# Causal masks of the second attention: from added mask matmuls on PE to a masked maximum on DVE and a select on POOL, with the values between the second and third score tile

## The chip, the cores and the metric

One NeuronCore of a Trainium2 chip runs the whole kernel. The metric is the time of the device in microseconds (us). Engines are named as the profile names them: PE (matrix engine; PEld are its weight loads), DVE (vector), ACT (scalar, with exp), POOL (GpSimd), SP (queue of DMAs). Each runs its own list of instructions in order; semaphores order them against one another.

## What is computed

A network of two layers on x of 2 x 1024 x 128 (float32): an attention without a mask with 8 heads, a routed feed-forward, the second attention, and a feed-forward with experts chosen by the first row. The change is in the second attention: 16 heads of width 8, causal.

```python
def _L1_attn_ref(x, w_qkv, w_out):
    ...
    H = N_HEADS
    dh = D // H
    scale = dh ** (-0.5)
    qkv = x @ w_qkv
    q, k, v = jnp.split(qkv, 3, axis=-1)
    ...
    q = _apply_rope(q, cos, sin)
    k = _apply_rope(k, cos, sin)
    scores = jnp.einsum('bhqd,bhkd->bhqk', q, k) * scale
    causal = jnp.tril(jnp.ones((S, S), dtype=bool))
    scores = jnp.where(causal, scores, jnp.finfo(scores.dtype).min)
    attn = jax.nn.softmax(scores, axis=-1)
    out = jnp.einsum('bhqk,bhkd->bhqd', attn, v)
    out = out.transpose(0, 2, 1, 3).reshape(B, S, D)
    return out @ w_out
```

## The kernel before

The second attention works in 8 units (`U1`): a unit is one batch entry and four heads (`HG`, index `r`). Two things are done for each unit.

**Maxima.** The largest causal score of each query is needed before any exp. For it PE makes score tiles with queries on the partitions (`scores_max1`), and DVE reduces each along its columns (`maximum1`). There are 40 such pieces a unit (`MX1`, 10 for each head), in two banks of PSUM (`MAX1_BANKS`): piece n waits for DVE's reduction of piece n-2 (`max1_done`). 24 pieces lie on the diagonal; four a half are made of two tiles (128 and 384 columns), so a unit has 32 diagonal tiles and 16 others. In a diagonal tile the last 128 columns need the mask.

**Scores, exps, values.** A unit has ten steps k (`ST1`, `K1`): a step is one 128-row tile of keys, or two, against up to 512 queries, for four heads. In a step PE makes four score tiles with the keys on the partitions (`scores1`, r = 0 to 3) into four banks, ACT takes two banks at a time through exp into `pt` (`exps1`, two instructions a step), and PE multiplies `pt` with the values (`values1`), one step behind: in step k stand the values of step k-1, and those of step 9 at the unit's end. Steps 0, 1, 2 (first half of the queries) and 7, 8, 9 (second half) are diagonal. Steps 1 and 8 hold two key tiles with 384 and 128 queries; 2 and 9 hold 256 queries. The first 128 queries of each diagonal key tile need the mask. So a unit has eight diagonal blocks of 128 keys x 4 heads x 128 queries.

The maxima of unit u+1 are made during the steps of unit u: five pieces in each of steps 0 to 7 (`MX1_STEP`), in slots `piece(k, n)`. Besides, PE transposes queries and keys of later units (`turn_stack`, steps 0, 1, 6, 7; ACT copies them, keys in four copies), contexts (steps 2 and 5) and the maxima (`turn_max1`, steps 8 and 9). The next unit's scores wait for ACT's copy of the latter (`m1_rows`). POOL stages queries, keys and values (`stage`). The last unit has no pieces. The maxima of unit 0 are made ahead of all, beside the last of the first layer's work (`mix`, `front_stats` and so on).

Both masks are matmuls with an identity of bf16 and a tile with -3e38 above the diagonal, added to the scores in PSUM: one for each diagonal tile in `scores_max1`, and `masks1` behind the scores of a diagonal step. Every engine writes out units 0, 1, 6 and 7 and loops over the four between.

```python
                for k in range(K1):
                    scores1(u, pp, 0, k, first)
                    scores1(u, pp, 1, k, first)
                    piece(k, 0)
                    scores1(u, pp, 2, k, first)
                    scores1(u, pp, 3, k, first)
                    piece(k, 1)
                    masks1(k)
                    piece(k, 2)
                    if k:
                        values1(u, pp, k - 1, first)
                    for n in range(3, max(MX1_STEP)):
                        piece(k, n)
```

## Time and profile before

| what | value |
|---|---|
| runs | 1005.47, 1004.99, 1002.1 us; median 1004.99 |
| profiled execution, its own time | 1005.47 us |
| its span, first to last instruction | 1003.5 us |
| PE, PE weight loads | 861.0 us (86%), 512.8 us (51%) |
| DVE, ACT, POOL | 622.5 us (62%), 498.1 us (50%), 310.7 us (31%) |
| second attention, score steps | from 633.9 to 951.6 us |
| mean granted clock of PE | 0.913 |

Busy times are of one profiled execution. In the timelines each row is a run of like instructions on one engine: start, length until the last one's end, and in brackets the idle time before it with what released it. Matmuls are pipelined, so their lengths overlap: the time that one holds PE is read from start to start.

### The profile page before, as it was taken

What the parts mean: (1) busy time and instruction counts of PE and PEld (TensorE: products, weight loads), DVE (VectorE), ACT (ScalarE), POOL (GpSimd) and SP (SyncE); (2) the same over time, 40 slices, a digit from 0 to 9 for tenths busy, and PEclk for the clock granted to TensorE, in tenths of its full rate; (3) what the DMA queues carried; (4) which work ended last, traced back from release to release, by engine and by line L of the source; (5) the groups of instructions that cost most, each with busy time, mean ns of one, the idle gap of its engine ahead of it and who ended that gap; (6) DMA issues with size and microseconds to landing.
All of it is one profiled execution on the core that took longest, in us unless ns stands there. A gap on an engine that the chain in (4) does not pass through costs nothing.

```text
span 1003.5 us, 15045 instructions
## 1 busy us (share of the span) xinstructions
PE 861.0 (86%) x5146; PEld 512.8 (51%) x5146; DVE 622.5 (62%) x1316; ACT 498.1 (50%) x843; POOL 310.7 (31%) x318
## 2 busy tenths in 40 slices
PE   6889898898998986699999445799999999999858
PEld 2454344443443334369988323555656556555445
DVE  5877778877887417663356499467475575754051
ACT  3325454554544653326656301566657656575642
POOL 3406555564654673461060660101201011000000
PEclk9869899998998996799999657799999999999969
DMA  9300000000000000021231200000000000000001
GB/s 326 121 0 2 1 1 2 1 1 0 1 1 0 2 1 0 29 74 57 61 104 30 87 16 1 1 1 1 1 1 1 1 0 0 0 1 1 1 1 43
DMA packets 22634, 24.38 MB, mean 24 GB/s; under 512 B 3591, under 2 KB 20105, under 8 KB 22314
## 3 DMA queue, kind: packets, MB, share of 16 engines
q1 hardware_dynamic: 19896, 17.90, 5.4%
q0 software_dynamic: 2048, 4.20, 1.4%
q10 hardware_dynamic: 626, 1.43, 0.4%
q8 instruction: 40, 0.66, 0.3%
q14 instruction: 24, 0.20, 0.1%
HBM read 14.34 MB, written 9.18 MB: 23 GB/s over the span
## 4 chain that ended last, share of the span: by engine, by line
PE 67%; DVE 22%; ACT 5%; issue 5%; DMA 1%; POOL 1%; DVEq 0%; ACTq 0%; SPq 0%; POOLq 0%
PE ps L1320 8%; PE ps L996 7%; PE ps L1004 6%; PE ps L973 6%; PE ps L1372 6%; DVE mx_part L1998 5%; PE ps L1346 4%; PE ps L1012 3%; PE ps L1263 3%; ACT rounded L594 2%; DVE mx_part L1603 2%; DVE cT L1633 2%; PE ps L962 2%; ACT pt L823 2%; PE ps L1174 2%
## 5 line engine op out<-in xcount | busy, mean ns | idle before, releaser
L651 ACT ACTIVATE pt<-ps 128x512 f32<-128x512 f32 x256 | 140.2, 596 | 129.8 <-PE ps L996 128.7
L1603 DVE TENSOR_REDUCE mx_part<-ps 128x1 f32<-128x512 f32 x256 | 163.0, 685 | 54.5 <-PE ps L973 52.6
L823 ACT ACTIVATE pt<-ps 128x1024 f32<-128x1024 f32 (+1 forms) x160 | 142.7, 938 | 86.8 <-PE ps L1346 45.7
L1998 DVE TENSOR_REDUCE mx_part<-ps 128x1 f32<-128x512 f32 (+3 forms) x256 | 138.8, 585 | 36.9 <-PE ps L1324 23.8
L1320 PE MATMUL ps<-rounded 128*128 128x512 f32 (+3 forms) x384 | 143.3, 426 | 12.3 <-DVE mx_part L1998 4.5
L973 PE MATMUL ps<-rounded 98*128 98x512 f32 x256 | 113.2, 462 | 24.0 <-DVE mx_part L1603 23.5
L996 PE MATMUL ps<-rounded 100*128 100x512 f32 x256 | 123.6, 495 | 6.5 <-ACT pt L651 4.0
L594 ACT ACTIVATE rounded<-ps 32x512 fp32r<-32x512 f32 (+2 forms) x134 | 79.6, 594 | 79.7 <-PE ps L1299 32.3
L1320 PEld LDWEIGHTS ps<-rounded 128*128 128x128 f32 x384 | 73.8, 204 | 76.1 <-DVE mx_part L1998 49.4
L1346 PE MATMUL ps<-rounded 128*128 128x512 f32 (+3 forms) x384 | 104.2, 371 | 8.9 <-ACT pt L823 7.2
L1998 DVE TENSOR_REDUCE mx<-ps 128x1 f32<-128x128 f32 (+3 forms) x128 | 57.1, 487 | 83.5 <-PE ps L1324 82.1
L486 POOL TENSOR_TENSOR xnT<-pt 128x512 f32<-128x512 f32 x64 | 80.6, 1280 | 82.3 <-ACT pt L651 82.3
L486 POOL TENSOR_TENSOR xn<-pt 128x512 f32<-128x512 f32 x64 | 80.5, 1286 | 79.4 <-ACT pt L651 79.4
L996 PEld LDWEIGHTS ps<-rounded 100*128 100x128 f32 x256 | 49.9, 198 | 76.0 <-ACT pt L651 42.1
L973 PEld LDWEIGHTS ps<-rounded 98*128 98x128 f32 x256 | 53.2, 210 | 53.0 <-DVE rounded L1596 27.4
L1372 PE MATMUL ps<-pt,v_cur 128*9 128x512 f32 (+3 forms) x768 | 76.9, 488 | 0.1
L1004 PE MATMUL ps<-pt,ckv 128*32 128x512 f32 x512 | 74.0, 652 | 0.9 <-ACT pt L651 0.9
L1346 PEld LDWEIGHTS ps<-rounded 128*128 128x128 f32 x384 | 60.7, 191 | 24.1 <-ACT pt L823 17.0
L558 POOL COPY v_cur<-early 128x288 f32 (+1 forms) x8 | 3.4, 426 | 221.3 <-PE ps L1372 221.3
L1964 DVE TENSOR_TENSOR pt<-ps,pt 128x352 f32<-128x352 f32 x46 | 24.0, 523 | 52.2 <-ACT pt L769 52.1
L594 ACT ACTIVATE pt<-ps 128x128 f32<-128x128 f32 (+2 forms) x96 | 37.6, 393 | 25.6 <-PE ps L1255 14.5
L1324 PE MATMUL ps<-mask_qk,identb 128*128 128x128 bf16 x256 | 50.0, 238 | 0.0
(249 smaller groups left out, 1280.3 us busy)
## 6 DMA issues: line engine op xcount, KB each, us to landing
wm<-in_wm SPq DMA_DIRECT2D x1, 4896.0 KB, 15.3
kstage<-to_experts SPq DMA_DIRECT2D x10, 256.0 KB, 3.2
of_experts<-pt SPq DMA_DIRECT2D x10, 256.0 KB, 2.4
to_experts<-kstage SPq DMA_DIRECT2D x4, 512.0 KB, 4.1
wm<-in_experts SPq DMA_DIRECT2D x1, 1028.0 KB
x<-in_x SPq DMA_DIRECT2D x4, 256.0 KB, 5.9
out<-x SPq DMA_DIRECT2D x4, 256.0 KB, 2.3
to_experts<-kstage SPq DMA_DIRECT2D x2, 448.0 KB, 4.5
```

The costliest lines, as they stand in the source:

```text
L486: nc.gpsimd.tensor_tensor(pair_sum[j % 2][i], pt0(0, i), pt0(1, i), ALU.add).then_inc(pair_add, 1)
L594: return nc.scalar.activation(dst, src, ACT.Copy)
L651: nc.scalar.activation(pt0(k, i), ps[:, ST0_BANKS[i % 2], :], ACT.Exp, scale=SCALE0).then_inc(exp_done, 1)
L823: nc.scalar.activation(pt[:, 4 * (t % 2) + 2 * g:4 * (t % 2) + 2 * g + 2, 0:w], ps[:, ST1_BANKS[2 * g]:ST1_BANKS[2 * g] + 2, 0:w], ACT.Exp ...
L973: mm(ps[:, max_bank(u, n), :], cq[0:NZ, b * S + j * P:b * S + (j + 1) * P], key_stack[u % 2][0:NZ, h, c * CH:(c + 1) * CH], start=True, st ...
L996: mm(ps[:, ST0_BANKS[i % 2], :], key_stack[pp][0:NZM, h, k * P:(k + 1) * P], query_stack[pp][0:NZM, h, c * CH:(c + 1) * CH], start=True, s ...
L1004: ins = mm(ps[ctx_rows(pp, i), CTX_BANK, :], ckv[:, k, u // UH, :], pt0(k, i), start=(k == 0), stop=(k == TS - 1))
L1320: ins = mm(bank[:, o:o + w], query_stack1[pp][:, i * P:(i + 1) * P], key_stack1[pp][:, r, c * CH:c * CH + w], start=(o == 0), stop=not diag)
L1346: ins = mm(ps[:, ST1_BANKS[r], o:o + w], key_stack1[pp][:, r, j * P:(j + 1) * P], query_stack1[pp][:, q0:q0 + w], start=(o == 0), stop=not ...
L1372: ins = mm(ps[RS * r:RS * r + DH + 1, CTX_BANK, CH - w:CH], v_cur[pp][:, j, r, :], pt[:, 4 * (t % 2) + r, o:o + w], start=(j == 0), stop=( ...
L1603: v.tensor_reduce(mx_part[u % 2][:, o:o + 1], ps[:, max_bank(u, n), :], AX_X, ALU.max).then_inc(max_done, 1)
L1998: v.tensor_reduce(dst, ps[:, banks[s % len(banks)], o:o + w], AX_X, ALU.max).then_inc(max1_done, 1)
```

## The change

Mask matmuls go: `masks1` and the `mask_qk` loop in `scores_max1` are taken out. In their place DVE's maximum of a diagonal tile adds a float32 tile `later` of 128x512 (zeros, and -3e38 above the diagonal in the last 128 columns) in the same operation (`tensor_tensor_reduce`, in place in PSUM), and POOL sets the masked weights in `pt` to zero after exp (`affine_select`, one for each diagonal block). The values of a diagonal step wait for the select (`masked1`), which waits for both exps of the step. POOL's staging for unit u+2 now stands after the selects of steps 0 to 2 of unit u. In each step PE's order becomes score, piece, score, piece, values of the step before, score, piece, score, piece, piece. The loops are written out on all engines. One load (64 KB less, 256 KB more) changes.

```diff
@@ -553,11 +556,21 @@ pool
+            def mask(u, k):
+                if DIAG1[k]:
+                    pool.wait_ge(exp1_done, u * (2 * K1) + (2 * k + 2))
+                for o, w in DIAG1[k]:
+                    block = pt[:, 4 * (k % 2):4 * (k % 2) + HG, o:o + P]
+                    nc.gpsimd.affine_select(block, block, [[0, HG], [1, P]], ALU.is_ge, 0.0, base=0,
+                                            channel_multiplier=-1).then_inc(masked1, 1)
...
-            with pool.Fori(1, U1 // 2) as i:
-                for pp in range(2):
-                    stage(i * 2 + pp, pp, True)
+            for u in range(U1):
+                for k in range(K1_FIRST):
+                    mask(u, k)
+                if u and u + 1 < U1:
+                    stage_values(u + 1, 1 - u % 2)
+                if u + 2 < U1:
+                    if u == 0:
+                        pool.wait_ge(rope_step, 2 * NCH)
+                        pool.wait_ge(v_out, NT)
+                    stage(u + 2, u % 2)
+                for k in range(K1_FIRST, K1):
+                    mask(u, k)
@@ -1314,15 +1331,9 @@ pe, scores_max1
-                             key_stack1[pp][:, r, c * CH:c * CH + w], start=(o == 0), stop=not diag)
-                if diag:
-                    for i, o, w in parts:
-                        ins = mm(bank[:, o + w - P:o + w], identb[:], mask_qk[:], start=False,
-                                 stop=(o == parts[-1][1]))
+                             key_stack1[pp][:, r, c * CH:c * CH + w], start=(o == 0), stop=(o == parts[-1][1]))
@@ -1341,24 +1352,11 @@ pe, masks1 and values1
-                for r in range(HG):
-                    for j, o, w in parts:
-                        ins = mm(ps[:, ST1_BANKS[r], o:o + P], identb[:], mask_kq[:], start=False,
-                                 stop=(o == parts[-1][1]))
-                    if r % 2:
-                        ins.then_inc(st1_mm, 1)
...
-                pe.wait_ge(exp1_done, u * (2 * K1) + (2 * t + 2))
+                if DIAG1[t]:
+                    pe.wait_ge(masked1, u * NDIAG1 + DIAG1_UPTO[t])
+                else:
+                    pe.wait_ge(exp1_done, u * (2 * K1) + (2 * t + 2))
@@ -1387,17 +1388,12 @@ pe, unit1
-                    scores1(u, pp, 0, k, first)
-                    scores1(u, pp, 1, k, first)
-                    piece(k, 0)
-                    scores1(u, pp, 2, k, first)
-                    scores1(u, pp, 3, k, first)
-                    piece(k, 1)
-                    masks1(k)
-                    piece(k, 2)
-                    if k:
-                        values1(u, pp, k - 1, first)
-                    for n in range(3, max(MX1_STEP)):
+                    for r in range(HG):
+                        scores1(u, pp, r, k, first)
+                        piece(k, r)
+                        if k and r == 1:
+                            values1(u, pp, k - 1, first)
+                    for n in range(HG, max(MX1_STEP)):
@@ -1995,7 +1986,12 @@ dve, maximum1
-                    v.tensor_reduce(dst, ps[:, banks[s % len(banks)], o:o + w], AX_X, ALU.max).then_inc(max1_done, 1)
+                    tile = ps[:, banks[s % len(banks)], o:o + w]
+                    if c == i // TC:
+                        v.tensor_tensor_reduce(tile, tile, later[:, CH - w:CH], 1.0, NEG, ALU.add, ALU.max,
+                                               dst).then_inc(max1_done, 1)
+                    else:
+                        v.tensor_reduce(dst, tile, AX_X, ALU.max).then_inc(max1_done, 1)
@@ -1432,13 +1428,8 @@ pe (alike on act, dve)
-            with pe.Fori(1, U1 // 2 - 1) as i:
-                unit1(i * 2, 0)
-                unit1(i * 2 + 1, 1)
+            for u in range(U1):
+                unit1(u, u % 2, first=(u == 0), s=(u + 1 < U1), t=(u + 2 < U1))
```

Three places show what this moves. The first is PE in step 1 of unit 0, from its third score tile on. Rows with 128x384 and 128x128 out of L1346 are the two parts of a score tile, L1320 a piece of the maxima, L1372 the values. Before:

```order
L1346 MATMUL ps<-rounded 128x384 [waits exp1_done]
L1346 MATMUL ps<-rounded 128x128
L1346 MATMUL ps<-rounded 128x384
L1346 MATMUL ps<-rounded 128x128
L1320 MATMUL ps<-rounded 128x256 [waits max1_done]
L1324 MATMUL ps<-mask_qk,identb 128x128
L1358 MATMUL ps<-mask_kq,identb 128x128 x8
L1320 MATMUL ps<-rounded 128x256 [waits max1_done]
L1324 MATMUL ps<-mask_qk,identb 128x128
L1372 MATMUL ps<-pt,v_cur 9x512 [waits exp1_done,v_copied]
L1372 MATMUL ps<-pt,v_cur 9x512 x3
L1320 MATMUL ps<-rounded 128x512 [waits max1_done]
```

The same step now, from the first piece on; scores are L1356, pieces L1335, values L1373. The values wait for POOL's `masked1`:

```order
L1335 MATMUL ps<-rounded 128x256 [waits max1_done]
L1356 MATMUL ps<-rounded 128x384
L1356 MATMUL ps<-rounded 128x128
L1335 MATMUL ps<-rounded 128x256 [waits max1_done]
L1373 MATMUL ps<-pt,v_cur 9x512 [waits masked1,v_copied]
L1373 MATMUL ps<-pt,v_cur 9x512 x3
L1356 MATMUL ps<-rounded 128x384 [waits exp1_done]
L1356 MATMUL ps<-rounded 128x128
L1335 MATMUL ps<-rounded 128x256 [waits max1_done]
L1356 MATMUL ps<-rounded 128x384
L1356 MATMUL ps<-rounded 128x128
L1335 MATMUL ps<-rounded 128x512 [waits max1_done] x2
```

The mask rows (L1324, L1358) are gone, and the values moved ahead of the third and fourth score tile of their step; two pieces and two scores that stood ahead of them stand behind.

The second is DVE at the start of the maxima of a unit: four pieces of two tiles, before (register instructions are of the loop):

```order
L1994 ISA
L1998 TENSOR_REDUCE mx<-ps 128x1 [waits s1_mm]
L1998 TENSOR_REDUCE mx<-ps 128x1
L1994 REGISTER_ALU
L1998 TENSOR_REDUCE mx<-ps 128x1 [waits s1_mm]
L1998 TENSOR_REDUCE mx<-ps 128x1
L1994 REGISTER_ALU
L1998 TENSOR_REDUCE mx<-ps 128x1 [waits s1_mm]
```

and now, where each tile has two instructions, of which the second writes 128x1:

```order
L1991 ISA ps,mx<-ps,later 128x128 [waits s1_mm]
L1991 ISA mx 128x1
L1991 ISA ps,mx<-ps,later 128x384
L1991 ISA mx 128x1
L1991 ISA ps,mx<-ps,later 128x128 [waits s1_mm]
L1991 ISA mx 128x1
L1991 ISA ps,mx<-ps,later 128x384
L1991 ISA mx 128x1
```

The reduction of each diagonal tile became a pair.

The third is POOL now, from behind the staging in one middle unit to the staging in the next. The rows are the selects of steps 7, 8 (two) and 9 of the unit, then of steps 0, 1 (two) and 2 of the next, then the copy of values and the first copy of the staging. Before, POOL had no instruction between two stagings but the copy of values.

```order
L572 AFFINE_SELECT pt<-pt 128x4x128 [waits exp1_done] x2
L572 AFFINE_SELECT pt<-pt 128x4x128
L572 AFFINE_SELECT pt<-pt 128x4x128 [waits exp1_done] x3
L572 AFFINE_SELECT pt<-pt 128x4x128
L572 AFFINE_SELECT pt<-pt 128x4x128 [waits exp1_done]
L563 COPY v_cur<-early 128x288 [waits pv1_mm]
L550 COPY xn<-big 128x256 [waits staged,m1_turn]
```

Eight selects a unit came in, in front of the staging as well as behind it.

## Rows read from the trace of the kernel before

**Rows 1.** Stretches: us, busy us of each engine (instructions), PE clock, DMA.

```profile
718.00:759.50 41.50, 39.37 (x296) 23.48 (x292) 25.94 (x55) 26.09 (x36) 5.06 (x10) 1.00 0.01 2
```

**Rows 2.** Waits from 677 to 922 us: us, times, longest.

```profile
PEld ps L1320 <- DVE mx_part L1998: 41.1, 69, 1.0
```

**Rows 3.** DVE timeline, step 0 of the unit that starts at 719.73.

```profile
721.85 2.62 DVE L1998 TENSOR_REDUCE mx<-ps 128x1 f32<-128x128 f32 x7 [0.18 <-PE ps L1324]
725.00 0.42 DVE L1998 TENSOR_REDUCE mx<-ps 128x1 f32<-128x256 f32 x1 [0.54 <-PE ps L1324]
```

**Rows 4.** PE timeline of the same unit, steps 1 and 5.

```profile
725.61 0.61 PE L1358 MATMUL ps<-mask_kq,identb 128*128 128x128 bf16 x8
726.03 0.36 PE L1320 MATMUL ps<-rounded 128*128 128x256 f32 x1
...
727.38 0.49 PE L1320 MATMUL ps<-rounded 128*128 128x512 f32 x1
...
727.75 0.48 PE L1320 MATMUL ps<-rounded 128*128 128x512 f32 x1
...
738.56 1.04 PE L1372 MATMUL ps<-pt,v_cur 128*9 128x512 f32 x8
739.54 0.73 PE L1320 MATMUL ps<-rounded 128*128 128x512 f32 x2
```

**Rows 5.** ACT timeline, end of the unit.

```profile
753.69 2.39 ACT L594 ACTIVATE rounded<-ps 32x512 fp32r<-32x512 f32 x4 [0.62 <-PE ps L1299]
756.11 1.94 ACT L823 ACTIVATE pt<-ps 128x1024 f32<-128x1024 f32 x2
...
758.85 1.08 ACT L823 ACTIVATE pt<-ps 128x512 f32<-128x512 f32 x2 [0.31 <-PE ps L1358]
```

**Rows 6.** PE timeline, first row of the unit and its end.

```profile
719.73 0.73 PE L1346 MATMUL ps<-rounded 128*128 128x512 f32 x2 [0.22 <-ACT rounded L594]
...
757.19 0.51 PE L1346 MATMUL ps<-rounded 128*128 128x256 f32 x2 [0.47 <-ACT pt L823]
...
760.22 0.62 PE L1372 MATMUL ps<-pt,v_cur 128*9 128x256 f32 x8
761.06 0.73 PE L1346 MATMUL ps<-rounded 128*128 128x512 f32 x2 [0.22 <-ACT rounded L594]
```

**Rows 7.** Groups by line and shape, POOL: count, busy us, mean ns, idle.

```profile
L486 POOL TENSOR_TENSOR xnT<-pt 128x512 f32<-128x512 f32 x64 | 80.6, 1280 | 82.3 <-ACT pt L651 82.3
...
L464 POOL TENSOR_SCALAR xn<-x,mv,lnv 128x128 f32<-128x128 f32 x8 | 6.3, 789 | 1.7 <-DVE lnv L1551 1.7
...
L547 POOL COPY xn<-big 128x256 f32 x12 | 4.8, 400 | 38.7 <-PE ps L1333 37.2 <-POOL kstage L555 1.0 <-issue 0.5
...
L558 POOL COPY v_cur<-early 128x288 f32 x6 | 2.6, 426 | 221.3 <-PE ps L1372 221.3
...
L575 POOL MEMSET kstage<- 128x1024 f32 x1 | 1.0, 977 | 0.0
```

**Rows 8.** Groups by line and shape, DVE.

```profile
L1998 DVE TENSOR_REDUCE mx_part<-ps 128x1 f32<-128x512 f32 x160 | 103.7, 686 | 21.1 <-PE ps L1320 12.6 <-PE ps L1324 8.2
...
L1596 DVE TENSOR_TENSOR rounded<-ps,rounded 33x512 fp32r<-33x512 f32 x32 | 22.2, 695 | 12.1 <-ACT rounded L594 11.6
...
L1532 DVE BATCH_NORM_AGGREGATE mv<-stats 128x2 f32<-128x6 f32 x32 | 5.0, 169 | 0.0
```

**Rows 9.** PE timeline of the last unit: steps 4 and 7 begin.

```profile
934.56 0.73 PE L1346 MATMUL ps<-rounded 128*128 128x512 f32 x2
...
941.93 1.40 PE L1346 MATMUL ps<-rounded 128*128 128x512 f32 x4
```

**Rows 10.** DVE timeline, maxima of unit 0.

```profile
584.26 4.43 DVE L1904 COPY norm<-stats 128x4 f32<-128x4 f32 x1
```

**Rows 11.** POOL timeline, the same time.

```profile
583.35 3.54 POOL L574 MEMSET rounded<- 128x4096 f32 x1
```

More of the change, by code:

```diff
@@ L93 @@
 K1_FIRST = [c for c, _ in ST1].index(1)
+DIAG1 = [[(o, w) for j, o, w in parts if j >= c * TC] for c, parts in ST1]
+DIAG1_UPTO = [sum(map(len, DIAG1[:k + 1])) for k in range(K1)]
+NDIAG1 = DIAG1_UPTO[-1]
 MX0_FIRST = [(h, j, c) for c in range(QH) for j in range(TS) for h in range(HP)]
@@ L200, in build @@
         identb = sb("identb", [P, P], BF16)
-        mask_qk = sb("mask_qk", [P, P], BF16)
-        mask_kq = sb("mask_kq", [P, P], BF16)
+        later = sb("later", [P, CH])
         ones = sb("ones", [P, P])
@@ L387, in _ @@
                 sp.dma_start(x[:, c * TC:(c + 1) * TC, :], xd[c]).then_inc(x_in[c], 16)
-            loads = [(identb, "identb"), (gw, "gw"), (tri, "tri"), (mask_qk, "mask_qk"),
+            loads = [(identb, "identb"), (gw, "gw"), (tri, "tri"), (later, "later"),
                      (prefix, "prefix"), (kcount, "kcount"), (block_no, "block_no")]
@@ L393, in _ @@
             sp.dma_start(wm[:], d["wm"]).then_inc(wm_in, 16)
[L394 removed]
+            loads = [(wqkv, "wqkv"), (wout, "wout"), (cos, "cos"), (sin, "sin"),
                      (wr, "wr"), (br, "br"), (ecount, "ecount")]
@@ L555, in stage, with stage_values @@
                     nc.gpsimd.tensor_tensor(lo, raw, hi_a.bitcast(F32), ALU.subtract).then_inc(staged, 1)
-                if wait:
+            def stage_values(u, pp):
+                if u >= 2:
                     pool.wait_ge(pv1_mm, u * K1 - K1)
@@ L569, in _ @@
             pool.wait_ge(v_ones, 1)
-            stage(0, 0, False)
+            stage(0, 0)
+            stage_values(0, 0)
             gather(1)
@@ L1343, in scores1 @@
                 for j, o, w in parts:
-                    diag = j >= c * TC
                     q0 = (c + 1) * CH - w
                     ins = mm(ps[:, ST1_BANKS[r], o:o + w], key_stack1[pp][:, r, j * P:(j + 1) * P],
-                             query_stack1[pp][:, q0:q0 + w], start=(o == 0), stop=not diag)
-                if not diag and r % 2:
+                             query_stack1[pp][:, q0:q0 + w], start=(o == 0), stop=(o == parts[-1][1]))
+                if r % 2:
                     ins.then_inc(st1_mm, 1)
-            def masks1(t):
-                c, parts = ST1[t]
-                if parts[0][0] < c * TC:
-                    return
-                for r in range(HG):
-                    for j, o, w in parts:
-                        ins = mm(ps[:, ST1_BANKS[r], o:o + P], identb[:], mask_kq[:], start=False,
-                                 stop=(o == parts[-1][1]))
-                    if r % 2:
-                        ins.then_inc(st1_mm, 1)
             def values1(u, pp, t, first):
@@ L1434, in _ @@
             turn_stack(1, 1, 1, (stacked, 5))
-            unit1(0, 0, first=True)
-            unit1(1, 1)
-            with pe.Fori(1, U1 // 2 - 1) as i:
-                unit1(i * 2, 0)
-                unit1(i * 2 + 1, 1)
-            unit1(U1 - 2, 0, t=False)
-            unit1(U1 - 1, 1, s=False, t=False)
+            for u in range(U1):
+                unit1(u, u % 2, first=(u == 0), s=(u + 1 < U1), t=(u + 2 < U1))
             turn_context1(U1 - 1, 1, (ctx1_out, 4 * U1 - 2))
@@ L2049, in _ @@
             split_max1(0, 0)
-            unit1(0, 0, first=True)
-            unit1(1, 1)
-            with dve.Fori(1, U1 // 2 - 1) as i:
-                unit1(i * 2, 0)
-                unit1(i * 2 + 1, 1)
-            unit1(U1 - 2, 0)
-            unit1(U1 - 1, 1, s=False)
+            for u in range(U1):
+                unit1(u, u % 2, first=(u == 0), s=(u + 1 < U1))
             contexts_out1(U1 - 1, 1)
```

27 lines of the change are left out of this document (9 added, 18 removed).

## The prediction

> **What bounds the kernel now.** I cut the second attention out by the stretches view and then read one middle unit in the timelines, engine by engine. A unit is 41.33 us from its first score matmul to that of the next (719.73 to 761.06) [rows 6]. In that stretch PE is busy 39.4 of 41.5 us, DVE 25.9, ACT 26.1, POOL 5.1, at full clock [rows 1]. PE looks like the bound, but the chain has three parts. In steps 0 to 7 PE also issues the maxima pieces of the next unit into two banks, and DVE must drain each: the weight loads of pieces waited 41.1 us for DVE over the six middle units, 6.9 us a unit [rows 2], and in step 0 DVE runs seven reductions without a gap [rows 3]. In steps 1 and 7 PE paces itself. At the unit's end ACT paces: four key copies of 2.39 us together, then both exps of step 8, to 758.05, then step 9 [rows 5], while PE waits between its scores [rows 6]. POOL is idle but for 5 us.
>
> **The parts, with two unknowns: M, one affine_select of 128x(4x128), and a, one accumulator read behind a masked maximum.**
>
> *Masks leave PE.* Eight masks of scores-for-values hold PE from 725.61 to 726.03, 0.42 us [rows 4]: 32 a unit are 1.7 us. A masked 512 tile takes 0.37 us to the next (727.38 to 727.75); unmasked, two take 0.73 with a last of 0.49, so 0.24 [rows 4]: 0.13 for each of 8. For the 24 narrower masks I estimate 0.05, as their weight loads overlap. Together 3.9 us a unit. It only comes back where PE paces: step 1 (0.42 + 3 x 0.05 + 2 x 0.13 = 0.8) and step 7 (0.21 + 0.05 + 4 x 0.13 = 0.8). In steps 0, 2, 5 and 6 the pieces wait for DVE; steps 8 and 9 are counted below. The values' new place lets DVE run dry once, for about 0.2. I take -1.4.
>
> *Masks on DVE.* The 32 masked tiles a unit keep one streaming operation each: a reduction of 512 from PSUM takes 686 ns, a two-input operation with one input in PSUM and 512 columns 695 [rows 8]. So I take it that the masked maximum streams as the reduction did. But the order shows a second instruction behind each, writing 128x1. Its cost: below by nothing (if it overlaps), above by the smallest DVE operation on 128 partitions, 0.17 us [rows 8]; I take a = 0.10, as it streams nothing. Sixteen of the 32 lie in steps 0 and 6, where the narrow tiles come and DVE paces; the rest fit gaps like the 0.54 us at 725.00 [rows 3]. So +16a = +1.6. VectorE: DVE Perf Modes of the Trainium skill, section "Two Vector instructions with no wait between them", says an operation that writes out its accumulator is two instructions; the order agrees, and no run yet shows its price.
>
> *Masks on POOL.* Values of a diagonal step now wait for both exps, and then for one select, or two in steps 1 and 8, in order on POOL. What is M? A copy of 256 takes 0.40 and of 288 0.426, so 0.8 ns a column and 0.61 for 512; memset of 1024 takes 0.98, half of it 0.49; a two-input operation on 512 takes 1.28 [rows 7]. Select has one input, like the copy, but computes a comparison too, so M = 0.8, ends 0.5 and 1.28. The 128x128 tensor_scalar at 0.79 us (6 ns a column) [rows 7] says that it can be far slower. GPSIMD Engine Reference of the Trainium skill, section "Performance pitfalls for Q7 kernels", gives 2.03 cycles an element for compare-and-select bodies, 1.03 if unrolled. At 1.2 GHz, with the copy's 0.19 us of start, that would make M 1.06 or 0.63, and the sum below, which moves by 43 us for each us of M, 1050 or 1031.
>
> The end of a unit: before, from the end of step 8's exps (758.05) to the next unit's scores (761.06) is 3.0 us [rows 5, 6]. After, one thing waits for the next: two selects (2M), values of step 8 (0.98, as 738.56 to 739.54 [rows 4]), two scores of step 9 (0.5 [rows 6]), its second exp (0.54, half of 1.08 [rows 5]), a select (M), the last values (0.62 [rows 6]) and some six hand-overs of 0.06: 3.0 + 3M. So the end grows by 3M = +2.4. Behind the waiting values stand scores 2 and 3 of step 9, so ACT waits too.
>
> Step 2: the values of step 1 wait for two selects. Between the last score of step 1 and them PE still issues two pieces, a transpose group, two scores and two pieces, with one wait for DVE, some 2.1 us; the second exp takes 1.0 with 0.25 to start it. The slack is about 0.85, so 2M - 0.85 = +0.75. The single selects of steps 0, 2 and 7 fit the slack. POOL's stage (5 us) now comes after step 2, and its output is first read in step 6, some 12 us later: nothing.
>
> A unit: -1.4 + 1.6 + 2.4 + 0.75 = +3.35; seven units (0 to 6): +23.5.
>
> *The last unit* has no pieces, so nothing hides anything. Before, steps 4 to 6 take 7.37 us (934.56 to 941.93 [rows 9]), 2.46 a step. With values between the scores the chain of a step is values 0.98, two scores 0.73 [rows 4], one exp 1.0 [rows 5], hand-overs 0.15: 2.86. Ten steps: +4.0, less about 2 of masks gone from PE, +1.8 to +2; and all eight selects, 8M = 6.4. So +8.2.
>
> *Before the first unit*, DVE is the chain, with 32 masked tiles of unit 0. The first 16 come before a copy that took 4.43 us because POOL was in memsets of 3.54 and more at the time [rows 10, 11]; it ends when they do, so 16a vanish there. The other 16 count: +1.6. SBUF — State Buffer of the Trainium skill, section "SBUF: two separate sides", says the pair shared by DVE and GpSimd is an exclusive lock, for DVE operations in a two-port mode or with two SBUF inputs; the long copy agrees. The masked maximum reads one input from PSUM, so by that rule selects don't block it.
>
> *The rest* I cost at nothing: loops written out drop a few register instructions that engines issue ahead of their waits, and the wider load of `later` has its first reader more than 500 us after it. If the first were uncovered, it would be a gain of some tenths of a us a unit; if the second, the time of 192 KB more on one queue.
>
> Sum: 1005.47 + 23.5 + 8.2 + 1.6 = 1038.8 for the profiled execution's own time; the median of the runs is 0.5 lower. I say 1038.
>
> **Rivals.**
> 1. *Masks pay (faster).* The mechanism is PE's 3.9 us a unit: if pieces, now spread evenly between scores, keep DVE fed, the 6.9 us of waiting [rows 2] shrinks and all 3.9 come back. With selects at 0.5 and free reads a unit is -3.9 + 1.5 = -2.4, seven -17, the last unit +5.8: 994. It decides from 2.3 us returned a unit ((5.8 + 7 x 1.5)/7). Against it: DVE's own work in step 0 does not shrink [rows 3], and the end of the unit is ACT's. 0.08.
> 2. *Cheap selects.* M = 0.5, a = 0: a unit +1.5 + 0.15 - 1.4 = +0.25, seven +1.8, last +5.8: 1013. For it: memset's rate. 0.14, of it 0.04 within 0.3%, by a little luck on PE.
> 3. *Slow selects or a lock.* M = 1.28 and a = 0.17: a unit +3.8 + 1.7 + 2.6 - 1.4 = +6.7, seven +47, last +12, front +2.6: 1067; at the tensor_scalar's rate well over 1100. For it: two-input operations [rows 7]. 0.13.
> 4. *Nothing moves*, as selects hide in ACT's time at the end of a unit and DVE absorbs the reads: 1005. Against it: values need the select, and the next unit's scores stand behind them. 0.02.
> The forecast (selects of 0.6 to 1.2 on the chain, 1018 to 1060): 0.63.
>
> **Numbers.** 0.3% is about what a measurement of this kernel can tell from no change. Slower by over that: 0.63 + 0.10 + 0.13 = 0.86; within: 0.04 + 0.02 = 0.06; faster 0.08. The range leaves out rival 1, half a share of 4, and the far part of 3: 1010 to 1062.
>
> **What would show it.** Right: AFFINE_SELECT on POOL at 0.6 to 1.1 us x64; values in steps 9 and 2 waiting for POOL; units of 44 to 45.5 us, the last about 35; a second DVE row x256 of about 0.1. Wrong: a unit under 42 us; selects under 0.5; the weight loads of pieces waiting for DVE much less than 6.9 us a unit; or the masked maximum taking longer than 0.7 us at 512 columns, which would make DVE the bound of every step.

## The result and the profile after

| what | before | after |
|---|---|---|
| median of 8 runs each, lowest to highest | 1004.49 us, 1001.59 to 1005.47 | 1026.38 us, 1024.3 to 1029.14 |
| ratio after / before, 95% interval | | 1.0225, 1.0209 to 1.0242 |
| profiled execution, own time and span | 1005.47 and 1003.5 us | 1029.14 and 1027.4 us |
| mean granted clock of PE | 0.913 | 0.893 |

The forecast was 1038 us, slower; slower it was, by less. Times, ratios and intervals are of executions that ran at the usual clock; among all runs one (of the ten of e3, below) took 1297.79 us at a mean granted clock of 0.548, and it enters no ratio, only e3's median. The page of after, its head and two of its groups (busy, mean ns, idle time before with its releaser):

```profile
span 1027.4 us, 13689 instructions
PE 844.8 (82%) x4634; PEld 493.9 (48%) x4634; DVE 635.1 (62%) x1572; ACT 502.0 (49%) x843; POOL 350.6 (34%) x382
...
L572 POOL TENSOR_SCALAR_AFFINE_SELECT pt<-pt 128x512 f32<-128x512 f32 x64 | 40.0, 637 | 307.7 <-ACT pt L845 307.7
...
L1994 DVE TENSOR_REDUCE mx_part<-ps 128x1 f32<-128x512 f32 x128 | 83.1, 686 | 22.6 <-PE ps L1335 22.6
```

PE has 512 mask matmuls less and 16 us less to do, and the program is 24 us longer. One select is 637 ns on average (636 to 641 over all 64). The stretches of after are two middle units, the last unit, and what follows it; they answer to [rows 1]. A row gives the stretch, its length, the busy time of PE, its weight loads, DVE, ACT and POOL, PE's clock, and the DMA share and GB/s.

```profile
765.80:808.80 43.00, 37.15 (x225) 21.08 (x226) 27.62 (x87) 26.55 (x35) 9.95 (x18) 0.96 0.00 0
808.80:851.50 42.70, 36.76 (x225) 20.02 (x225) 27.32 (x87) 26.50 (x35) 9.95 (x18) 0.96 0.00 1
...
937.90:972.90 35.00, 24.20 (x152) 11.19 (x152) 1.10 (x4) 18.95 (x22) 5.00 (x8) 0.89 0.00 1
972.90:1026.90 54.00, 39.89 (x188) 28.52 (x188) 18.41 (x77) 16.27 (x29) 0.00 (x0) 0.78 0.07 20
```

The first surprise stands in the clock's column: 0.96, where a unit of before had 1.00, and 0.89 in the last unit. From ACT's last copy of contexts of one unit to that of the next, units 1 to 5 take 42.93 us on average (680.14 to 894.80, over 5), where they took 41.25 (678.51 to 884.76), and unit 6, which has no transposes, 43.14 in place of 39.42. So the two profiled executions differ like this: up to the first score -0.65 us (633.21 against 633.86), units 0 to 6 +14.4 (304.73 against 290.32), the last unit +8.1 (34.96 against 26.85), and from its end to the end of the execution's own time +1.8 (56.24 against 54.44). Together that is 23.7, the whole difference.

**The unit's end.** PE, ACT and POOL at the end of the unit that starts at 765.65, answering to [rows 5] and [rows 6]. This end ran at full clock (the unit's start did not, as shown below):

```profile
803.00 0.50 PE L1356 MATMUL ps<-rounded 128*128 128x256 f32 x2 [0.46 <-ACT pt L845]
805.21 1.05 PE L1373 MATMUL ps<-pt,v_cur 128*9 128x384 f32 x16 [1.71 <-POOL pt L572]
806.19 0.51 PE L1356 MATMUL ps<-rounded 128*128 128x256 f32 x2
806.53 0.46 PE L1344 MATMUL ps<-identr,qstage 128*128 128x128 f32 x4
808.09 0.62 PE L1373 MATMUL ps<-pt,v_cur 128*9 128x256 f32 x8 [1.10 <-POOL pt L572]
808.64 0.50 PE L1356 MATMUL ps<-rounded 128*128 128x512 f32 x1
```

```profile
801.93 1.94 ACT L845 ACTIVATE pt<-ps 128x1024 f32<-128x1024 f32 x2
...
806.73 0.60 ACT L845 ACTIVATE pt<-ps 128x512 f32<-128x512 f32 x1 [1.89 <-PE ps L1356]
```

```profile
803.93 1.23 POOL L572 TENSOR_SCALAR_AFFINE_SELECT pt<-pt 128x512 f32<-128x512 f32 x2 [4.11 <-ACT pt L845]
807.40 0.64 POOL L572 TENSOR_SCALAR_AFFINE_SELECT pt<-pt 128x512 f32<-128x512 f32 x1 [2.24 <-ACT pt L845]
```

Read it as a chain: exps of step 8 end at 803.87, two selects to 805.16, values, two scores, the second exp of step 9 (806.73), a select to 808.04, values at 808.09, next unit at 808.64. From 803.87 that is 4.77 us, where 3.01 stood before: 1.76 more, for three selects of together 1.87. Step 2's values wait less: in the next unit the pair's selects end at 817.66 and the values start at 817.71, 0.12 us after PE's previous work.

**DVE.** The first maxima made beside the next unit, answering to [rows 3]. The second row of each pair is the accumulator read, the instruction that writes the maximum out:

```profile
809.46 0.30 DVE L1991 CUSTOM_DVE_ANT_0 ps<-ps,later 128x128 f32<-128x128 f32 x1 [8.79 <-PE ps L1335]
809.68 0.14 DVE L1991 DVE_READ_ACCUMULATOR2_ANT mx<- 128x1 f32 x1
809.68 0.60 DVE L1991 CUSTOM_DVE_ANT_0 ps<-ps,later 128x384 f32<-128x384 f32 x1
810.19 0.14 DVE L1991 DVE_READ_ACCUMULATOR2_ANT mx<- 128x1 f32 x1
810.19 0.33 DVE L1991 CUSTOM_DVE_ANT_0 ps<-ps,later 128x128 f32<-128x128 f32 x1
...
811.75 0.31 DVE L1991 CUSTOM_DVE_ANT_0 ps<-ps,later 128x128 f32<-128x128 f32 x1
```

A read is 0.14 us long, but the next maximum starts with it, at the same 809.68 and 810.19. Three pairs of 128 and 384 columns go from 809.46 to 811.75, 0.76 us a pair. In [rows 3] the seven reductions are three such pairs and one of 256 columns, and the pairs go from 721.85 to 724.05, 0.73 a pair. Where DVE had no idle time, the next operation started 0.46 us after a plain maximum of 384 columns and 0.51 after a masked one (least of 39 and of 42 in the two traces), and 0.20 and 0.21 after one of 128. So a masked pair holds DVE some 0.06 us longer, with two reads of together 0.28 in it: nearly all of a read is hidden. How much of the 0.06 is the read's and how much the second input's is not separated.

**The clock.** The start of the unit whose end was shown, three stretches and PE's rows:

```profile
760.00:762.00 2.00, 0.41 (x8) 0.20 (x12) 0.00 (x0) 1.22 (x3) 1.23 (x2) 1.00 0.02 4
...
764.00:766.00 2.00, 1.32 (x9) 0.47 (x10) 0.00 (x0) 0.62 (x2) 0.63 (x1) 0.50 0.00 0
766.00:768.00 2.00, 2.00 (x7) 1.62 (x7) 0.89 (x5) 0.94 (x2) 0.00 (x0) 0.50 0.00 0
```

```profile
761.59 1.05 PE L1373 MATMUL ps<-pt,v_cur 128*9 128x384 f32 x16 [1.70 <-POOL pt L572]
...
766.78 0.63 PE L1356 MATMUL ps<-rounded 128*128 128x512 f32 x1
```

PE had waited 1.70 us for selects before 761.59; then its clock fell to half (1.2 of 2.4 GHz) and stayed there into this unit's scores: a matmul of 512 columns is 0.63 us where it was 0.50 at 808.64. Every middle unit of after has a stretch at half clock, at its start or at its end. A body that begins with it is 38.1 to 38.3 us long where one without is 37.17, and an end with it 5.2 to 5.6 where one without is 4.77.

### The profile page after: what moved, and what is told of

Its sections match the earlier page's. It is cut to its first block, busy times and chain, and to the rows that moved or that the text cites. A ratio compares the mean times of both kernels' runs of the same rounds, so it can differ in the third digit from the quotient of the medians.

```text
span 1027.4 us, 13689 instructions
## 1 busy us (share of the span) xinstructions
PE 844.8 (82%) x4634; PEld 493.9 (48%) x4634; DVE 635.1 (62%) x1572; ACT 502.0 (49%) x843; POOL 350.6 (34%) x382
## 4 chain that ended last, share of the span: by engine, by line
PE 66%; DVE 20%; ACT 6%; issue 4%; POOL 3%; DMA 1%; ACTq 0%; POOLq 0%; SPq 0%; DVEq 0%
PE ps L1335 7%; PE ps L1373 7%; PE ps L1013 7%; PE ps L1356 6%; PE ps L990 6%; PE ps L1021 6%; ACT pt L845 3%; PE ps L1029 3%; POOL pt L572 3%; PE ps L1280 2%; DVE ps L1991 2%; DVE cT L1624 2%; ACT rounded L616 2%; DVE mx_part L1594 2%; DVE mx_part L1994 2%
## 5 line engine op out<-in xcount | busy, mean ns | idle before, releaser
L845 ACT ACTIVATE pt<-ps 128x1024 f32<-128x1024 f32 (+1 forms) x160 | 148.8, 940 | 118.3 <-PE ps L1356 117.2
L1594 DVE TENSOR_REDUCE mx_part<-ps 128x1 f32<-128x512 f32 x256 | 163.0, 685 | 54.6 <-PE ps L990 52.9
L1991 DVE CUSTOM_DVE_ANT_0 ps<-ps,later 128x128 f32<-128x128 f32 (+3 forms) x256 | 120.4, 515 | 97.4 <-PE ps L1335 94.6
L1335 PE MATMUL ps<-rounded 128*128 128x512 f32 (+3 forms) x384 | 145.5, 421 | 22.5 <-DVE mx_part L1994 9.4
L572 POOL TENSOR_SCALAR_AFFINE_SELECT pt<-pt 128x512 f32<-128x512 f32 x64 | 40.0, 637 | 307.7 <-ACT pt L845 307.7
L1356 PE MATMUL ps<-rounded 128*128 128x512 f32 (+3 forms) x384 | 130.6, 393 | 3.0 <-ACT pt L845 3.0
L1335 PEld LDWEIGHTS ps<-rounded 128*128 128x128 f32 x384 | 77.7, 211 | 69.8 <-DVE mx_part L1994 29.8
L1373 PE MATMUL ps<-pt,v_cur 128*9 128x512 f32 (+3 forms) x768 | 81.4, 514 | 30.5 <-POOL pt L572 27.0
L1356 PEld LDWEIGHTS ps<-rounded 128*128 128x128 f32 x384 | 69.6, 200 | 61.3 <-ACT pt L845 40.6
L1994 DVE TENSOR_REDUCE mx_part<-ps 128x1 f32<-128x512 f32 x128 | 83.1, 686 | 22.6 <-PE ps L1335 22.6
L616 ACT ACTIVATE pt<-ps 128x128 f32<-128x128 f32 (+2 forms) x96 | 37.7, 393 | 28.3 <-PE ps L1272 14.4
L528 POOL DMA_INDIRECT xnT<-of_experts,slot_i x32 | 30.9, 964 | 55.8 <-DMA of_experts<-pt 46.5
```

Of the source, the lines that this page charges most:

```text
L616: return nc.scalar.activation(dst, src, ACT.Copy)
L845: nc.scalar.activation(pt[:, 4 * (t % 2) + 2 * g:4 * (t % 2) + 2 * g + 2, 0:w], ps[:, ST1_BANKS[2 * g]:ST1_BANKS[2 * g] + 2, 0:w], ACT.Exp ...
L1335: ins = mm(bank[:, o:o + w], query_stack1[pp][:, i * P:(i + 1) * P], key_stack1[pp][:, r, c * CH:c * CH + w], start=(o == 0), stop=(o == p ...
L1356: ins = mm(ps[:, ST1_BANKS[r], o:o + w], key_stack1[pp][:, r, j * P:(j + 1) * P], query_stack1[pp][:, q0:q0 + w], start=(o == 0), stop=(o ...
L1373: ins = mm(ps[RS * r:RS * r + DH + 1, CTX_BANK, CH - w:CH], v_cur[pp][:, j, r, :], pt[:, 4 * (t % 2) + r, o:o + w], start=(j == 0), stop=( ...
L1594: v.tensor_reduce(mx_part[u % 2][:, o:o + 1], ps[:, max_bank(u, n), :], AX_X, ALU.max).then_inc(max_done, 1)
```

## Experiments

To compare them I cut a unit in two: its **body**, from its first score matmul to the end of step 8's exps, and its **end**, from there to the next unit's first score. Body and end are of middle units (1 to 5) at full clock, but for the two rows marked; in after and e9 no unit kept full clock from start to end, so body and end stand there for different units. The last unit is measured between ACT's last copies of contexts. Ratios are to the kernel before, measured beside each run; its median was 1002.15 us beside e1 to e4, 1002.08 beside e5 to e8, 1002.12 beside e9 to e12, and 1004.49 beside after. So where the text compares runs with after, it takes the difference of the ratios times 1004.5.

| run | median us | ratio, 95% interval | body | end | last unit |
|---|---|---|---|---|---|
| before | | | 38.28 | 3.01 | 26.85 |
| after | 1026.38 | 1.0225, 1.0209 to 1.0242 | 37.17 | 4.77 | 34.96 |
| e1_unroll | 999.29 | 0.997, 0.9951 to 0.9989 | 38.14 | 2.92 | 26.85 |
| e2_order_alone | 1008.89 | 1.0082, 1.0058 to 1.0106 | 39.00 | 2.90 | 28.83 |
| e3_after_old_order | 996.58 | 0.9955, 0.993 to 0.9981 | 36.57 | 3.54 | 24.58 |
| e4_no_select | 999.41 | 0.9971, 0.9952 to 0.9989 | 36.99 | 3.96 (half clock) | 27.84 |
| e5_double_select | 1080.38 | 1.0759, 1.0729 to 1.0789 | 40.3 (lowered) | 8.67 (lowered) | 45.66 |
| e6_split_new_order | 1012.47 | 1.0116, 1.0083 to 1.0148 | 36.99 | 4.09 | 32.37 |
| e7_dve_masks_alone | 992.46 | 0.9903, 0.9883 to 0.9923 | 37.03 | 2.92 | 26.83 |
| e8_pool_selects_alone | 999.03 | 0.9961, 0.9946 to 0.9976 | 37.41 | 3.54 | 24.58 |
| e9_last_unit_old | 1011.26 | 1.0089, 1.0071 to 1.0108 | as after | as after | 24.89 |
| e10_split_old_order | 992.22 | 0.9917, 0.9892 to 0.9942 | 36.54 | 3.09 | 23.64 |
| e11_selects_last_unit | 989.07 | 0.9874, 0.9858 to 0.989 | 37.04 | 2.92 | 24.57 |
| e12_selects_not_at_end | 988.96 | 0.9871, 0.9854 to 0.9887 | 36.54 | 2.92 | 24.57 |

### The parts apart

**e1_unroll**: the kernel before with its loops written out, on every engine as in the change, and nothing else.

```diff
-            with pe.Fori(1, U1 // 2 - 1) as i:
-                unit1(i * 2, 0)
-                unit1(i * 2 + 1, 1)
+            for u in range(U1):
+                unit1(u, u % 2, first=(u == 0), s=(u + 1 < U1), t=(u + 2 < U1))
```

> The kernel before with its loops over the four middle units written out on PE, ACT, DVE and POOL, nothing else. Theory (the loss is the selects on the chain, made long by the place of the values): no change, 1004 within 2 us. Rival (writing out costs: instructions fetched, other timing): part of the 22 us shows here, 1008 or more.

Measured: 0.3% (2.9 us) faster, where the theory had no change; a middle unit is 41.06 us in place of 41.29, body and end 0.1 each. The last unit is the same.

**e2_order_alone**: e1, with the values between the second and third score tile; all masks stay on PE, each pair's behind its second tile.

```diff
+                    for r in range(HG):
+                        scores1(u, pp, r, k, first)
+                        if r % 2:
+                            masks1(k, (r - 1, r))
+                        piece(k, r)
+                        if k and r == 1:
+                            values1(u, pp, k - 1, first)
```

> The kernel before, written out, with the changed order in each step (score, piece, score, piece, values, score, piece, score, piece, piece); both masks stay on PE, those of a pair of heads right behind the pair's second score tile. Theory: the place of the values costs about 0.36 us a step in the last unit alone (+2 to +4 us) and little elsewhere: 1005 to 1010. Rival (the order itself is the loss): 1018 or more, units of 43 us.

Measured: against e1 the body grew by 0.86 us, the end not at all, the last unit by 1.98. The order costs by itself, with no select in the program. (The masks' new place, each pair's behind its second tile, is part of this edit and was not run apart.) The median lies in the theory's range.

**e3_after_old_order**: the changed kernel with both masks off PE, but the values behind all four score tiles, as before.

```diff
-                        if k and r == 1:
-                            values1(u, pp, k - 1, first)
...
+                    piece(k, 2)
+                    if k:
+                        values1(u, pp, k - 1, first)
```

> The changed kernel (masks on DVE and POOL, written out), with the order of before in each step, so that the values stand behind all four score tiles. Theory: a select no longer delays score tiles 2 and 3 and so not the second exp of the next step; the end of a unit grows by 0.7 us instead of 1.9, masks off PE give 1.4 back, the last unit is no longer than before: 1000 to 1008. Rival (the maxima with their accumulator reads on DVE are the loss, whatever the order): 1015 or more.

Measured: 0.45% faster than the kernel before, more than the theory had, and 27 us faster than the changed one. The end of a unit in PE's timeline:

```profile
792.00 0.50 PE L1356 MATMUL ps<-rounded 128*128 128x256 f32 x2 [0.41 <-ACT pt L845]
793.28 1.05 PE L1373 MATMUL ps<-pt,v_cur 128*9 128x384 f32 x16 [0.79 <-POOL pt L572]
794.27 0.53 PE L1344 MATMUL ps<-identr,qstage 128*128 128x128 f32 x4
794.73 0.62 PE L1373 MATMUL ps<-pt,v_cur 128*9 128x256 f32 x8
```

All of step 9's scores now go ahead of the waiting values, so step 9's exps and its select run beside the values of step 8: only the 0.79 us for the pair is left. But two neighbouring units differ:

```profile
755.40:795.50 40.10, 35.61 (x225) 20.02 (x225) 27.27 (x87) 25.85 (x35) 9.93 (x18) 1.00 0.00 1
795.50:836.70 41.20, 36.82 (x225) 20.31 (x225) 27.27 (x87) 25.80 (x34) 9.92 (x18) 0.96 0.00 1
```

The one at clock 0.96 is 1.1 us longer with the same work.

**e4_no_select**: the changed kernel without selects; later keys keep their weights in the values' sum (the masked maxima stay).

```diff
-                if DIAG1[t]:
-                    pe.wait_ge(masked1, u * NDIAG1 + DIAG1_UPTO[t])
-                else:
-                    pe.wait_ge(exp1_done, u * (2 * K1) + (2 * t + 2))
+                pe.wait_ge(exp1_done, u * (2 * K1) + (2 * t + 2))
...
-                for k in range(K1_FIRST):
-                    mask(u, k)
```

> The changed kernel without any select on POOL; values wait for the exps alone, so the weights of later keys are left in (the output differs). Theory: the selects cost 3 x 0.64 + 0.4 = 2.3 us in each of seven units and 8 x 0.64 = 5.1 in the last: 21 us less than the changed kernel, 1005 to 1009. Rival (selects are hidden; order or DVE cost the time): 1020 or more.

Measured: 25.5 us less than after, where the theory had 21. The body gives back 0.18, so step 2 hardly paid. The end is 3.96 us where e1 has 2.92, though nothing waits for POOL: here, too, PE's clock falls, at the end of units 0 to 5, behind waits of 0.46 us at most. Unit 6, whose end kept full clock, has an end of 2.77; against it after's 4.77 is 2.0 more for selects of together 1.87. Two stretches of the end of one unit:

```profile
791.00:793.00 2.00, 1.75 (x17) 0.66 (x18) 0.00 (x0) 1.18 (x3) 0.00 (x0) 0.66 0.04 8
793.00:795.00 2.00, 1.78 (x14) 0.96 (x14) 0.00 (x0) 1.08 (x2) 0.00 (x0) 0.50 0.00 0
```

**e5_double_select**: every select twice, the second behind a wait for the first.

```diff
+                    for _ in range(2):
+                        nc.gpsimd.affine_select(...).then_inc(masked1, 1)
+                        mask1_n[0] += 1
+                        pool.wait_ge(masked1, mask1_n[0])
```

> The changed kernel with every select done twice, one behind the other. It tells whether the selects lie on the path that sets the end, and with what share of their length. Theory (a select is on the path where two follow one another at the unit's end and in step 2, and in each diagonal step of the last unit): a second select costs what the first did. Leaving the selects out gave back 27 us of 64 selects, so doubling them costs as much again: about 1053 us, with unit 0 to 6 near 45 us and the last unit near 42 us. Rival (the loss is a fixed price of the hand-over, semaphores and the lowered clock, and the select's own length is hidden): 1026 to 1034 us.

Measured: 53.6 us more than after, twice what the theory said and far from the rival. Two selects with a wait between take 1.34 us (POOL's timeline of it):

```profile
829.61 1.34 POOL L575 TENSOR_SCALAR_AFFINE_SELECT pt<-pt 128x512 f32<-128x512 f32 x2 [3.44 <-ACT pt L850]
```

So 0.70 us a select were added, 45 us if all 64 are on the path, and the clock was between 0.88 and 0.93 in the middle units and 0.69 in the last. The theory scaled the loss from 64 single selects, of which those in steps 0, 1, 2 and 7 were nearly covered. The trace says where the rest came from. Bodies of like clock (0.95 to 0.96) grew from 38.2 to 40.3 us, 2.1 for the five selects added there, which take 3.5: part of the doubled length stayed covered. Ends grew from 4.77 to between 7.76 and 8.67, where three more selects take 2.1; those ends ran at a clock of 0.54 to 0.79. The last unit grew by 10.7, where eight take 5.6. What the ends and the last unit have beyond the selects' length goes with the lowered clock; its share was not measured apart.

**e6_split_new_order**: each select in two halves, one for each pair of heads, each waiting only for its own exp.

```diff
+                for g in range(2):
+                    if DIAG1[k]:
+                        pool.wait_ge(exp1_done, u * (2 * K1) + (2 * k + g + 1))
+                    for o, w in DIAG1[k]:
+                        block = pt[:, 4 * (k % 2) + 2 * g:4 * (k % 2) + 2 * g + 2, o:o + P]
```

> The changed kernel with each select in two halves, one for each pair of heads, and each half waiting only for its own exp, so that the first half runs beside the second exp. Theory (what costs is the time from the second exp's end to the select's end): the tail behind the second exp falls from one select (0.64 us, two: 1.23 us) to a half of it, which the select of 128x512 with some fixed part makes about 0.35 and 0.7 us: some 0.3 to 0.5 us less at each of five places a unit and 8 of the last, so 1009 to 1016 us. Rival (the fixed part of a POOL instruction and its hand-over weigh most, so that twice as many instructions cost as much): 1024 to 1032 us.

Measured: 11 us less than after; the theory had 10 to 17. Half a select is 408 ns, so splitting adds 0.18 of POOL's time for each; yet the end falls from 4.77 to 4.09, and four of the middle units keep clock 1.00 and take 41.07 us, as those of e1 do.

**e7_dve_masks_alone**: e1 with only the maxima's masks moved, to DVE. **e8_pool_selects_alone**: e1 with only the values' masks moved, to POOL. Old order in both. Each has one half of the change's own edit, and both have the change's order of POOL's staging. Against e1, e7 first, then e8:

```diff
-                        ins = mm(bank[:, o + w - P:o + w], identb[:], mask_qk[:], start=False,
-                                 stop=(o == parts[-1][1]))
...
+                        v.tensor_tensor_reduce(tile, tile, later[:, CH - w:CH], 1.0, NEG, ALU.add, ALU.max,
```

```diff
-                    masks1(k)
...
+                    pe.wait_ge(masked1, u * NDIAG1 + DIAG1_UPTO[t])
```

> The kernel before, written out, with the maxima's masks alone moved to DVE; the values' masks stay on PE, and so does the old order. Theory (a read of the accumulator lies beside the next operation, and the steps with pieces are bound by PE): 32 mask matmuls of about 0.06 us less a unit for PE against some 0.1 us more latency of a maximum, which leaves 996 to 1000 us, as the written out kernel (999.3) or a little less. Rival (the prediction's term, 16 accumulator reads of 0.10 us in the path of a unit): 999.3 plus 7 x 1.6 and the front's 1.6, less 7 x 0.8 for the masks, 1005 to 1008 us.

> The kernel before, written out, with the values' masks alone moved to POOL; the maxima's masks stay on PE, and so does the old order, in which four score tiles and three pieces stand between a step's exp and its values. Theory (in the old order a select is covered by that work but for the unit's end and the last unit, and the masks that go free PE there): 996 to 1000 us. Rival (selects are on the path at the unit's end in any order, three of them for seven units and eight in the last): 999.3 plus 7 x 1.9 plus 5.1, 1012 to 1018 us.

Measured: e7 gains 0.7% on e1, more than the theory had, 1.11 us in each body. e8 gains 0.73 in each body, loses 0.62 at each end, gains 2.27 in the last unit, and comes out level with e1. Its last unit, then what follows:

```profile
917.10:941.70 24.60, 21.84 (x152) 9.79 (x152) 1.09 (x4) 18.72 (x23) 4.96 (x8) 1.00 0.00 1
941.70:995.70 54.00, 37.56 (x188) 25.96 (x188) 18.29 (x77) 16.16 (x29) 0.00 (x0) 0.85 0.07 20
```

All eight selects stand in it, at full clock, and it is shorter than that of before: in the old order PE has two score tiles of other work behind each second exp.

### The last unit, and better versions

**e9_last_unit_old**: the changed kernel, old order in the last unit alone.

```diff
-                        if k and r == 1:
+                        if k and r == (1 if s else HG - 1):
```

> The changed kernel with the values behind the fourth score tile again in the last unit alone. It measures how much of the loss in the last unit (8.1 us) is the order's. Theory (behind four score tiles a select lies beside PE's work, since the written out kernel with selects in the old order has a last unit of 24.6 us): the last unit falls from 35.0 to 24.6 us, and with the tail's clock near 0.83 again to about 2 us more than that: 1014 to 1016 us. Rival (eight selects are on the path of a unit without pieces in any order, 5.1 us): 1019 to 1022 us.

Measured: 14 us less than after, from the place of the values in one unit; the theory had 10 to 12. The last unit and what follows:

```profile
934.10:959.00 24.90, 22.59 (x152) 10.17 (x152) 1.10 (x4) 18.73 (x23) 4.94 (x8) 0.95 0.00 1
959.00:1012.00 53.00, 36.39 (x188) 25.46 (x188) 18.29 (x77) 16.14 (x29) 0.00 (x0) 0.83 0.07 20
```

Ten us come from the unit, and the part behind it, whose code is the same, has a clock of 0.83 again.

**e10_split_old_order**: e3 with the split selects of e6. **e11_selects_last_unit** and **e12_selects_not_at_end**: old order, maxima's masks on DVE, and a mask of the values goes to POOL where `on_pool` says so, else it stays on PE.

```diff
+def on_pool(u, k):                       # e11
+    return bool(DIAG1[k]) and u == U1 - 1
...
+def on_pool(u, k):                       # e12
+    return bool(DIAG1[k]) and (u == U1 - 1 or k < K1 - 2)
```

> The written out kernel with both masks off PE, the old order, and each select split by pairs of heads. Units of the same kernel with whole selects took 40.1 us where the granted clock was full and 41.4 to 41.6 where it fell at the unit's end. Theory (a shorter wait at the unit's end keeps the clock up, as splitting did in the new order): units of 40.0 us, last 24.6, 988 to 991 us. Rival (PE has too little to do at the unit's end without its masks, and the clock falls whatever the wait): units of 41.2 us, 995 to 998 us.

> The written out kernel in the old order, the maxima's masks on DVE, the values' masks on PE in units 0 to 6 and on POOL in the last unit alone. Theory (gains of parts add where they lie in different units): 992.5 us with masks on DVE alone, less 2.3 us that the last unit gained with selects on POOL: 989 to 991 us, units 39.95, last 24.6. Rival (with both masks' work gone PE's clock falls in the last unit and the tail): 992 to 995 us.

> As the one before, and in units 0 to 6 also the selects of steps 0, 1, 2 and 7 on POOL; the masks of steps 8 and 9, at the unit's end, stay on PE. Theory (a select costs at the unit's end alone, 0.62 us a unit, and its masks give back 0.46 us in the rest of the unit): the rest of a unit 36.6 us as with both masks off PE, its end 2.92 us, so 39.5 us a unit, last 24.6, 986 to 988 us. Rival (the clock falls with the masks of steps 0 to 7 gone, as it did with both off PE): units of 40.5 us or more, 993 to 996 us.

Measured: e10 shortens e3's end from 3.54 to 3.09, but in three of six middle units the clock still falls (0.96 or 0.97; their ends 3.8 to 4.4), so neither theory nor rival holds for all units. e11 and e12 never fall below 1.00 in a middle unit, and e12's units are 39.47 us as forecast: its end in PE's timeline, masks on PE, no wait for POOL:

```profile
790.49 0.50 PE L1366 MATMUL ps<-rounded 128*128 128x256 f32 x2 [0.41 <-ACT pt L854]
790.83 0.40 PE L1379 MATMUL ps<-mask_kq,identb 128*128 128x128 bf16 x4
791.16 1.05 PE L1396 MATMUL ps<-pt,v_cur 128*9 128x384 f32 x16
...
793.36 0.74 PE L1366 MATMUL ps<-rounded 128*128 128x512 f32 x2
```

Both are 1.3% faster than the kernel before, at 989 us, and not to be told apart. e12's median is above its theory's 986 to 988. Its shorter units save 3.0 us of 263 against e11, from the last copy of contexts of unit 0 to that of unit 7 in the two profiles, which the medians do not show. In its profile they are lost ahead of the second attention: ACT's copy of the turned input of its first projection (also into `cT`) comes at 593.80 against 590.89. That time lies between 588.8 and 596.8 in the profiles of all runs, without a pattern that I can name, so where e12's 3 us went stays open.

## Why the prediction came out as it did

**Right: the mechanism and the sign.** Selects stand on the chain at the unit's end and in the last unit, and values between the scores make the chain long. Of the signs named beforehand, the select's length, the rows of reads (256, but of 0.14 us) and the last unit (35 us) came as for the forecast; units of 42.9 us lie between the sign for it (44 to 45.5) and the one against (under 42). One sign against it came literally: the masked maximum takes 711 ns at 512 columns, over the 0.7 named, yet DVE did not become the bound, since bodies got shorter (e7). Rival 3's lock shows nowhere, all 64 selects being 636 to 641 ns long. And PE's pieces waited for DVE as before: with all their rows counted, the weight loads 44.6 us from 677 to 937 us, against 49.3, of which [rows 2] shows the larger part.

**The unit's end** was forecast at 3M. With M = 0.637 that is 1.9, and 1.76 was measured; only M, taken as 0.8, was off (0.16 x 3 = 0.5 us a unit). In the Trainium skill's GPSIMD Engine Reference, "Performance pitfalls for Q7 kernels", the unrolled figure of 1.03 cycles an element gave an estimate of 0.63; the trace's 0.637 agrees with it and not with the 2.03.

**Wrong: `16a = +1.6` for reading the accumulator**, and with it the front's +1.6. The rows show a read of 0.14 us, longer than the 0.10 that I took, but beside the next maximum: a pair of operations became 0.06 us longer, not 2a = 0.20. By that the sixteen are some 0.5 us of DVE's time (an estimate, 8 x 0.06), and how much of it reaches the body was not separated: e7 has all reads and no mask matmuls of the maxima, and its body is 1.11 us shorter. A second instruction is not a second duration in the chain: I priced its busy time. In the front the forecast of +1.6 was also too high. The -0.65 up to the first score says little, as the second attention begins at times 8 us apart in the profiles; but from that copy into `cT` to the first score it is 37.3 to 37.4 us in the four profiles without masked maxima and 37.6 to 37.9 in the ten with them (37.34 and 37.86 in before and after), so +0.3 to +0.5 there. "Two Vector instructions with no wait between them" (the Trainium skill, VectorE: DVE Perf Modes) gave the count of two; that they overlap is the rows' own finding.

**Masks leaving PE**, forecast -1.4 with 0.2 for the new order in it: both together take 1.57 off the body (e1 to e3), right in size. They give 1.11 and 0.73 alone, so they overlap a little. The masked maxima with their reads are in these figures, so masks and reads are measured together: forecast +0.2, measured -1.57.

**The order in units 0 to 6** was priced at that 0.2. It is 0.86 with masks on PE (e2) and 0.42 without (e3 to e4).

**Step 2**, `2M-0.85 = +0.75`: with the measured M it would be 0.4, and 0.18 was measured (e4 to after), for all the selects of the body.

**The lowered clock was not in the forecast.** A middle unit by its terms, against before: writing out -0.23, masks -1.57, order +0.42, step 2 +0.18, end +1.85 (4.77 less 2.92): +0.65, and body and end of after at full clock are together 41.94, which is +0.65. The mean was 42.93: by this difference another 0.99 us a unit is the clock, and in units 1 to 5 three bodies are longer by 0.9 to 1.1 and three ends by 0.4 to 0.8 where the clock was at half, together 4.96 over the five. So the forecast of +3.35 a unit became +1.64, and more than half of that is a cost that I did not name. Unit 6 (clock 0.90) grew by 3.7.

**The last unit**, forecast +8.2, was +8.1, but by other terms. Leaving the selects out gives back 7.1 us (e4), against 5.1 for eight of them: I put the other 2 down to the clock, 0.89 against 1.00, which was not taken apart. The order was +1.0 net of the masks (27.84 less 26.85 in e4 and e1), where I had 2. And 8M was tied to the last unit as such ("nothing hides anything"), which is wrong: in the old order all eight hide (e8, e9).

**Behind the second attention** nothing was forecast; +1.8 us, at clock 0.78. In the profiles of after, e5 and e6 the half clock of the last unit's close reaches into this part, and there it takes 54.5 to 54.9 us from the last copy of contexts to the end of the span; in the eleven others, e9 among them, 51.5 to 53.9. So it goes with how the last unit closes, by one profile of each kernel.

In all: 33.3 forecast, 23.7 measured in the profiles. With the reads counted at nothing and the masks at the measured sum of both, the forecast was too high over seven units by 11.2 for the reads, 3.9 at the end (2.4 against 1.85), 4.0 in step 2 (0.75 against 0.18) and 1.6 for writing out, and by 2.2 in the front; too low by some 7 for the clock (7 x 0.99), 2.1 in unit 6 beyond that, 1.8 for masks and order together (-1.15 against -1.4) and 1.8 behind it; 0.6 is left in unit 0. Errors of both signs made a sum that looks better than its terms. Rival 1's premise (masks pay) was true of the masks (e3 and e10 are faster than before); selects and the new order together turned the gain into a loss, and I gave the order too little weight as a cause of its own.

## What to carry to other kernels

- When an instruction goes between exps and values, price it together with the order: with two score tiles of other work behind the second exp a select of 0.64 us was free (a pair left a wait of 0.79), with none it cost its full length and more. Try the two edits apart before judging either.
- Send a mask to the idle engine only where slack covers it: here in the steps with work behind the exps and in the last unit; where the chain waits for each hand-over, the matmul of 0.05 us on the busy engine is the cheaper one.
- An instruction that is added to an engine costs the growth from start to start, not its busy time. Read it from a row where the engine runs without a gap.

## What the runs showed of the hardware

- PE's granted clock fell from 1.00 to 0.50 around the ends of units, and matmuls of 512 columns took 0.63 us in place of 0.50, in all seven profiled kernels without any of these mask matmuls on PE: after (units at 0.90 to 0.96), e3, e4, e5, e9, e10, and e6 (units 0 and 5). It did not around the ends of units 0 to 6 of before, e1, e2, e7, e8, e11 and e12, which all keep some masks on PE. It cost about 1 us a unit. It is not the length of a wait alone: e6 waits 1.25 us at an end and keeps 1.00 in four units, e4 waits 0.46 at most and falls at six ends of seven, and e8 and e3 have the same waits at an end (up to 0.79 us before the values) while only e3's clock falls. What decides it stays open: no run puts other work on PE in the masks' place.
- affine_select on 128x(4x128) took 637 ns, on 128x(2x128) 408; two in a row 1.23, with a wait between 1.34.
- A masked maximum (one input in PSUM, one in SBUF, 512 columns) took 711 ns against 686 for the plain one, with a read of 0.14 us that overlaps the next. Back to back it held DVE 0.51 us against 0.46 at 384 columns, 0.21 against 0.20 at 128.
- Loops written out in place of register loops: 0.2 us a unit of 41, 0.3% of the whole (e1), where I had costed nothing.
